# The loads of a value-bias ring move from SyncE's queue to ScalarE's, in a four-layer attention kernel

### What does this kernel compute?

```python
x = L0(x, ctx_2048, ...)          # time mix and channel mix, a scan over the sequence
x = L1(x, ctx_2048, mask, ...)    # attention, 16 heads of 16
x = L2(x, ctx_2048, ...)          # attention over channels
x = L3(x, ctx_2048, ctx_2048, ...)

def _cross_attention(q_in, kv_in, wq, bq, wk, bk, wv, bv, wo, bo, bias_k, bias_v):
    qh = (q_in @ wq + bq).reshape(b, q_len, H, K)
    kh = (kv_in @ wk + bk).reshape(b, t, H, K)
    vh = (kv_in @ wv + bv).reshape(b, t, H, K)
    kh = concat([kh, bias_k]); vh = concat([vh, bias_v])       # one more key and value per head
    weights = softmax(einsum('bqhk,bthk->bhqt', qh, kh) / sqrt(K))
    return einsum('bhqt,bthk->bqhk', weights, vh).reshape(b, q_len, H * K) @ wo + bo
```

### What does the change do?

ScalarE gets a part y of 16 steps, one for each load of value biases, each with the wait for its slot, and issues them on its own queue. SyncE keeps the one store of the biases to DRAM and its wait, and loads only weights from there on (LOADS is the same). The orders of all four compute engines are new; apart from the letter y each has the same letters in another order.

```diff
 TAKE = {
     "tensor":
-        "aaaaakaaaaakkaaaaarkkrarikrekkrerreerkkrkkrkrkskskkfkhfkkhkfkkheffhfhhfkhfhbbkkkkkkkbkkkkkkbkkkbkbbb"
-        "kfkhkkkkkfkkhfhkkkkkkkfkhfkkhkkkfkkkhkkkkqqqllqqllpqvllqpoovqpollvopovokookkkkfkkkkhkkkqqlqlqqllpqvl"
-        "qpollvoqpolvopovooolfhlllllllllllll",
+        "aaaaakaaaaakkaaaaarekrkkkrikrerarrkkrkkrkrerksksekhkfhkfkkefkhkffhfhhfkhfhkbkbkkkkkkkkkkbkkbkkbkbbbk"
+        "fkkhkkkkkfkkhfhkkkkkkkkfhkfhkkkkkfkkhkkkkqqlqlqqllpqvllqpooqvllpovokpovokkookkkkfkkhkkkqqqllqqllqpqv"
+        "llqpovollpovopovooolhflllllllllllll",
     "scalar":
-        "aaaakaaaaakesiaiekakssskefkehfhefewhfhwkwxbxkbxbkbbbwxxwkwfhkxfhxkwfwhwkfxhxwkqwqwqwlxlqqwpllqwvvllp"
-        "xxqvvpqxllvvwxpxvwvxxwkfwhxwqwkqwqxllqwqpwllqvvqxlwplxvvqlxpxlvvpwxvxvxwfhxllll",
+        "aaaakayyaaaaeisayyyeikkayeksssykfyheefhfwhekxfhwykwbykywxbbbbkxbxywkywxfwyhkxfhkwxfhkwxfhwxqwkwqwqll"
+        "qxqlpwqlvvplwqxlxqvvpxllvwvyxpxwvyvxwkwxfhwxqwxkqwqlqwlwqxlplwqvvpqllvqvxxpxllvvpxwxvvxwxhfllll",
     "vector":
-        "aaaaeaaaaaearrrrrkrrrrrrrkrrrrarkssfkhfkfhhffhfhhfhkbbbkbbkbbfhkfhfkhfhkfhfkfhhklklllpllpllvpvvvllpv"
-        "vvvlffhkhlklllpllplvvlplvvlpvvvvlfhfhllll",
+        "aaaaeaaaaaaerrkrrrrrrrkrrrrrrrakrsshkfhffkhffhfhhfhkbbbkbbkbbkfhffhkhfhkfhkfhfhklklllpllpvlvlplvvlpv"
+        "vvvlfhfkhlklllpllpvvllpvvllpvvvvlfhfhllll",
     "gpsimd":
-        "akkedaaarrrrrrrrresswewxxxwwwbbxwxxwwlxlwxwxwwwwwxxxxxwxwxxlwlwxwwwxwwxwxxxxxwllwxx",
+        "akkedaarrarrrrrrressexwwwwxxwbxbwwxxxwllxwwwwwxxwwxxxxwwxxwwllxwwxwxwwwxxxxxxxwllxw",
 }
@@ SyncE
-            def load_vrow(m):
-
-                if m == 0:
-                    sp.wait_ge(s["vb_made"], 1)
-                    load(biases_kept, (biases, vdiff))
-                    sp.wait_ge(biases_kept, 16)
-                if m >= VB_RING:
-                    sp.wait_ge(s["v_read"], m - VB_RING + 1)
-                load(vb_in[m % VB_RING], (vb[:, m % VB_RING, :], biases[m].partition_broadcast(P)))
...
-            load_vrow(0)
+            sp.wait_ge(s["vb_made"], 1)
+            load(biases_kept, (biases, vdiff))
+            sp.wait_ge(biases_kept, 16)
...
-            for m in range(1, SPLIT_PAIR):
-                load_vrow(m)
-                if m + KV_RING - 1 < SPLIT_PAIR:
-                    load_kv(m + KV_RING - 1)
+            for m in range(KV_RING, SPLIT_PAIR):
+                load_kv(m)
...
                 load_half(n, half)
-                kind, m = UNITS[n]
-                if kind == "kv" and half == 1:
-                    load_vrow(m)
@@ ScalarE
+            def part_y():
+
+                for m in range(ALL_PAIRS):
+                    yield f"value biases {m}"
+                    if m == 0:
+                        act.wait_ge(biases_kept, 16)
+                    if m >= VB_RING:
+                        act.wait_ge(s["v_read"], m - VB_RING + 1)
+                    act.dma_start(vb[:, m % VB_RING, :], biases[m].partition_broadcast(P)).then_inc(vb_in[m % VB_RING], 16)
+
```

More of the change, by code:

```diff
@@ L1250, in _ @@
             weave("scalar", {"a": part_a, "i": part_i, "s": part_s, "e": part_e, "b": part_b, "f": part_f, "h": part_h, "k": part_k, "l": part_l,
-                             "q": part_q, "p": part_p, "v": part_v, "w": part_w, "x": part_x})
+                             "q": part_q, "p": part_p, "v": part_v, "w": part_w, "x": part_x, "y": part_y})
         @block.vector
```

### Where does the old version spend its time?

How to read it: one execution, slowest core, us unless ns; L and a number is a source line. 1 busy time by engine, 2 the same in 40 slices (tenths; PEclk the granted TensorE clock), 3 DMA queues, 4 the chain that set the end, 5 groups by cost and what they waited for, 6 DMA issues and landing times.

```text
span 218.2 us, 5480 instructions; the slowest of 8 cores (215.4 to 218.2 us)
## 1 busy us (share of the span) xinstructions
PE 205.4 (94%) x2147; PEld 178.9 (82%) x2147; DVE 130.3 (60%) x275; ACT 120.9 (55%) x270; POOL 98.9 (45%) x95
## 2 busy tenths in 40 slices
PE   7799999999999999998989999989999999887994
PEld 6467776878888898988789998978889999776983
DVE  3549489782976495657632883656448767554400
ACT  2412417046354357649587885674787877454810
POOL 4344344471110644573759354258676264065300
PEclk9999999999998999999999899999999999999998
DMA  6994959334468355434587503356556112641101
GB/s 123 326 278 132 337 118 221 41 87 50 128 175 261 64 129 144 114 112 124 74 158 157 142 3 99 105 126 147 204 141 137 70 51 56 192 142 52 51 0 48
DMA packets 15370, 27.92 MB, mean 128 GB/s; under 512 B 2896, under 2 KB 5856, under 8 KB 15088
## 3 DMA queue, kind: packets, MB, share of 16 engines
q1 hardware_dynamic: 15200, 27.04, 48.4%
q0 software_dynamic: 144, 0.52, 1.0%
HBM read 27.28 MB, written 0.28 MB: 126 GB/s over the span
## 4 chain that ended last, share of the span: by engine, by line
PE 56%; DVE 16%; DMA 8%; ACT 8%; issue 4%; DVEq 3%; POOL 1%; SPq 1%; ACTq 0%
PE ps L473 53%; DMA raw<-in_qow 3%; DMA second_area<-in_ctx 3%; DMA raw<-in_fc 2%; ACT probs L1101 2%; DVE c_lo L1564 2%; ACT v_hi L1115 1%; DVE second_area L1553 1%; DVE r L1549 1%; POOL w_lo L1656 1%; ACT second_area L1115 1%; DVE red L1473 1%; DVE first_area L1333 1%; ACT w_hi L1239 1%; DVE second_area L1503 1%
## 5 line engine op out<-in xcount | busy, mean ns | idle before, releaser
L1656 POOL TENSOR_TENSOR w_lo<-raw,w_hi 128x512 fp32r<-128x512 f32 x54 | 69.1, 1294 | 61.9 <-ACT w_hi L1239 59.1
L1239 ACT CAST w_hi<-raw 128x512 fp32r<-128x512 f32 x54 | 32.8, 625 | 11.7 <-PE ps L473 7.1
L473 PE MATMUL ps<-first_area 128*128 128x256 f32 (+5 forms) x108 | 21.5, 374 | 0.9 <-DVE first_area L1277 0.9
L1564 DVE SCALAR_TENSOR_TENSOR c_lo<-ps,consts_sb,spread 128x256 fp32r<-128x256 f32 x32 | 13.3, 477 | 12.6 <-ACT spread L1225 12.5
L473 PEld LDWEIGHTS ps<-first_area 128*128 128x128 f32 (+4 forms) x108 | 15.9, 185 | 5.3 <-issue 2.8
L1177 ACT COPY kT<-ps 128x512 f32<-128x512 f32 x16 | 9.5, 591 | 19.2 <-PE ps L473 19.1
L1575 POOL TENSOR_TENSOR rs<-mv,minus_half 128x1 f32<-128x1 f32 x14 | 7.8, 559 | 20.9 <-DVE mv L1268 18.4
L1205 ACT ACTIVATE second_area<-ps,consts_sb 128x256 f32<-128x256 f32 x32 | 13.4, 472 | 4.8 <-PE ps L473 4.6
L1624 POOL TENSOR_TENSOR first_area<-first_area 128x512 f32<-128x512 f32 x8 | 10.2, 1272 | 9.8 <-DVE first_area L1333 8.3
L473 PE MATMUL ps<-ctxT,kv_ring 128*128 128x256 f32 x56 | 14.5, 388 | 0.0
L473 PE MATMUL ps<-v_hi,w_hi 128*128 128x256 f32 x80 | 13.9, 295 | 0.6 <-ACT v_hi L1115 0.6
(11 more groups left out here) (185 smaller groups left out, 456.0 us busy)
## 6 DMA issues: line engine op xcount, KB each, us to landing
raw<-in_qow SPq DMA_DIRECT2D x32, 256.0 KB, 4.8
raw<-in_kvw SPq DMA_DIRECT2D x18, 256.0 KB, 6.4
kv_ring<-in_kvw SPq DMA_DIRECT2D x7, 512.0 KB, 5.3
vb<-value_biases SPq DMA_DIRECT2D x16, 128.0 KB, 6.0
raw<-in_fc SPq DMA_DIRECT2D x8, 256.0 KB, 3.5
second_area<-in_sq SPq DMA_DIRECT2D x1, 1024.0 KB, 7.7
first_area<-in_sq SPq DMA_DIRECT2D x1, 1024.0 KB, 10.6
consts_sb<-in_consts SPq DMA_DIRECT2D x1, 834.0 KB, 5.0
```

What stands on the lines that cost most here:

```text
L473: return pe.matmul(out, lhsT, rhs, start=start, stop=stop, **kw)
L1239: act.copy(w_hi[half][:, n % SPLIT_RING], raw_half(n, half)).then_inc(s[f"hi_made_{half}"], 1)
L1564: last = ve.scalar_tensor_tensor(lo, mixed_values[m % 2][:, :, hd, :], col[:, at:at + 1], hi.bitcast(F32), ALU.add, ALU.subtract)
L1656: gp.tensor_tensor(w_lo[half][:, n % SPLIT_RING], raw_half(n, half), w_hi[half][:, n % SPLIT_RING].bitcast(F32), ALU.subtract)\
```

### How long did it take before?

| what | value |
|---|---|
| median of 3 runs | 219.16 us (218.76 to 220.29) |
| the profiled execution: its time | 220.0 us |
| its span on the slowest core (core 2) | 218.2 us |
| spans of the eight cores | 215.4 to 218.2 us |
| TensorE busy | 205.4 us (94%), x2147 |
| VectorE busy | 130.3 us (60%) |
| ScalarE busy | 120.9 us (55%) |
| GpSimd busy | 98.9 us (45%) |
| loads of value biases | x16, 128 KB each, median 6.0 us from issue to landing |

### What was predicted before the run?

TensorE was taken to set the time, busy for 205.4 of 218.2 us. From 219.16 us, plus 1.0 for issues on ScalarE, less 1.5 given back by the new orders, came 218.7 us, between 215.2 and 222.4.

### What happened to the run time?

Slower: a run takes 3.9% more time than it did.

The changed kernel took 228.21 us (226.38 to 229.63) beside 219.72 us for the kernel before: a ratio of 1.039, with an interval of 1.033 to 1.045. On a second chip the same two kernels took 229.79 and 219.53 us, a ratio of 1.046 (1.041 to 1.050). The change costs 8 to 10 us. One of the four executions of the kernel before was a slow one, at 242.15 us; the ratio leaves it out. The span of the slowest core went from 218.2 to 224.6 us in the profiled executions; that of the changed kernel was its quickest, at 226.38 us, so the profiles show 6.4 of the 8 to 10 us.

A forecast was written before the change was run, and what follows sets the result against it.

The forecast's parts named there:

- the direct gain on the path: SyncE's waits for value bias slots, 12.3 us, leave the way of weight loads; claimed gain on the path about 0 us.
- A second step that failed: ScalarE's waits for query weights (2.7 us) and the last layer's (1.9 us) move with its cast order, giving back 1.5 us.
- The waits for GpSimd's low parts: On SyncE, 98.8 us of waits for low parts, which free the slots of raw weights, were to stay.
- The 1.0 us that was forecast for the issues: Sixteen issues add 6.9 us to ScalarE's stream; two or three near the short softmax stages are on the path, about 1 us.
- ten or so: Of ScalarE's sixteen issues, about ten were to fall before 75 us, where TensorE runs through.
- The named way to the other side: ScalarE's issues wait in order for VectorE's reading, holding casts and exponentials: 225 us; chance 0.26 for slower by over 1%.

### Why was the prediction wrong?

The prediction said 218.7 us, no change to speak of; the kernel took 228.2 us beside 219.7, 3.9% more, and 229.8 beside 219.5 on a second chip.

**The main cause.** Two losses of about 4 us each, and both need the new orders. The first is the load of the first value bias. The change moved its issue from 16.1 us, ahead of three loads of 2.9 MB together, to 20.4 us behind them. It landed 11.1 us after its issue where it had taken 2.9, and VectorE, whose new order puts the addition that reads it ahead of the second of eight scans, waited 1.4 to 5.2 us for it on the eight cores of the profiled execution. Issuing that one load two steps earlier on ScalarE took 4.0 of 10.3 us back on the same chip (229.8 to 225.8 us, the kernel before 219.5). Both halves are needed: with the same late load and the old orders the kernel was 0.8% over, and five of eight cores didn't wait. The second loss is in the new orders themselves: with that load early they still cost about 1.9 points, and with all loads back on SyncE the new orders alone were 2.8% over (1.0 to 4.5).

**The clock in it.** TensorE waited for the addition too, 1.0 to 4.7 us, and behind that its granted clock from 30 to 40 us was 0.83 on five cores and 0.66 on one, so part of the stretch ran at the lower level, 1.2 GHz; the eight scans took 0.7 to 2.2 us longer on these six cores than the wait explains, and 0.1 us on the two that stayed at 1.00. With the load early all eight cores were at 1.00 there. The prediction had no term for it.

**The step that failed first:** "No instruction waited for a value bias on arrival. So the direct gain on the path is about 0 us." The measured term is a loss of 4.0 us. The sentence was read from the kernel before and taken over to the one after. It says that the loads were early enough where they stood. The diff moved the first one across three big loads, and both rows were at hand: the row of the tile with the first issue at 16.1 us, and SyncE's large loads right behind it. The two pieces of the diff were judged apart, the loads as harmless and the orders as neutral, while this part of the cost was in their meeting.

**A second step that failed:** the new orders would give back 1.5 us by moving ScalarE's waits for weights. They lose, and the larger of the two waits grew. ScalarE's wait for query weights on the slowest core, before and after:

```profile
ACT w_hi L1239 <- DMA raw<-in_qow: 2.7, 2, 1.6
```

```profile
ACT w_hi L1226 <- DMA raw<-in_qow: 3.9, 3, 1.9
```

Over the eight cores it was 1.3 to 4.0 us before, 2.1 to 5.5 after, and 5.1 to 8.2 with the first value bias early. The wait for the last layer's weights was 0.3 to 1.9 us before; after, it was gone on three cores and 0.2 to 2.3 us on the others. How much of this is on the path no run isolates. In whole time, with no core waiting for a value bias, the new orders and new loads are 2.7% over (2.3 to 3.2), of which the loads with the old orders account for 0.8%; the rest, about 1.9 points or 4 us, is the orders (from runs on two chips, so roughly). Two places of it show in the profiles:

- Steps of keys and values were moved out of the scans' stage into the next. With the early load, the median core takes 16.80 us in the scans instead of 17.84, and 53.59 instead of 51.45 us up to the third layer's softmax. At that point TensorE has done 680 products on core 0, as against 679 on core 7 of the kernel before. One microsecond is won and two are lost. The loads aren't the reason: with the new loads and the old orders up to 103 us that stage took 51.2 us on all eight cores.
- In the tail, TensorE and ScalarE take the second half of the tokens first, though VectorE norms the first half first. That stage takes 21.10 us or more on every core, and 20.07 to 20.12 with the old order behind 103 us. In whole time this could not be told from nothing: put back, it gave 0.3 points within overlapping intervals, and the stage ahead of it got longer.

The tail of the changed kernel on its slowest core: VectorE's norms (L1270) of the two halves, and TensorE's first turn of a half behind them:

```profile
204.36 0.41 DVE L1270 TENSOR_SCALAR second_area<-xres,mv,rs 128x256 f32<-128x256 f32 x1
204.85 0.55 POOL L1572 TENSOR_TENSOR rs<-mv,minus_half 128x1 f32<-128x1 f32 x1 [1.18 <-DVE second_area L1270]
205.51 0.41 DVE L1270 TENSOR_SCALAR second_area<-xres,mv,rs 128x256 f32<-128x256 f32 x1 [0.73 <-POOL rs L1572]
205.97 0.42 PEld L470 LDWEIGHTS ps<-consts_sb,second_area 128*128 128x128 f32 x4 [1.70 <-DVE second_area L1270]
```

The half that starts at 204.36 us is normed by 204.8, and TensorE waits until the other one is done at 205.9.

**What held.** The waits for GpSimd's low parts stayed on SyncE (98.8 before, 108.1 us after), so taking the value biases out of its queue freed nothing. An issue cost 0.33 us at the median on ScalarE, a little less than the 0.43 us on SyncE that the forecast went by. Everything in the moved loads together, the sixteen issues among it, cost 0.8% with the old orders: 1.7 us, with an interval of 0.1 to 3.3. The 1.0 us that was forecast for the issues lies in it, which is no close test. Eight of the sixteen, not ten or so, came before 75 us. The named way to the other side, ScalarE held in order by waits for VectorE's reading, did not occur: no such wait stands in ScalarE's list on any core. The loss came by a way that the prediction did not name.

**What the load met on its way.** The value bias was on a queue of its own, and still took 11.1 us. Its first packet moved 3.4 to 5.0 us after the issue on the eight cores, where it was 1.0 to 2.2 us with the load issued ahead of the three large ones. From then on the engines served both queues: from 25 to 30 us on the slowest core they moved 111 packets of SyncE's queue and 123 of ScalarE's (two value biases), but 880 KB of the one and 123 KB of the other, as a value bias goes in packets of 1 KB. The Trainium skill, DMA: Bandwidth & Descriptors, section Queues, rings and completion order, says that SyncE's and ScalarE's queues are rings on the same 16 DMA engines, and that each engine takes turns between the queues by packets. The trace agrees in both: the numbers of packets are within a quarter of each other on every core (111 to 251 beside 104 to 243), and an equal turn is a small share of the bytes. What fills the first 3.4 to 5.0 us isn't shown.

**What stays open.** With the early load the stage between the two additions took 46.6 us on the median core, where it was 44.8 in the changed kernel and 43.9 before, so part of what the stall's removal gave in the profiled execution is lost again there. TensorE waits in it for a norm of VectorE, 2.0 to 2.5 us on all eight cores; before, that wait was 0.15 us on five cores and on three none. Putting TensorE's filling steps back, with the stall in place, left a wait of 2.6 to 2.8 us and made the stage longer (47.7 us). Which step of the late orders makes it so sensitive was not isolated; neither was the 0.8% of the loads alone split between issue time and the rest.

### What carries over to other kernels?

When a load moves to another queue, look at what was ahead of it and behind it before and after, not only at whether its reader waited in the old trace: a queue of its own doesn't take it past megabytes that are already under way. When a change moves a transfer and the order of its reader at once, price them together, because the slack of one may be what pays for the other. Where work is only moved between two stages, count the instructions up to a common point: equal counts with a later time point at the move itself. And price a stall of TensorE above its length: here the stretch behind it ran at a lower granted clock on six of eight cores, which went with 0.7 to 2.2 us more.

### What did the runs show of the hardware?

- A load of 128 KB on ScalarE's queue, issued 1.3 us behind the last of three loads of 834, 1024 and 1024 KB on SyncE's queue, landed 11.1 us after its issue (9.0 to 12.7 on the eight cores). Issued by ScalarE at 16.0 to 17.5 us, ahead of them, it took 3.0 to 6.8 us on the eight cores; on SyncE's queue at 16.1 to 17.3 us, 2.9 to 5.9.
- While both queues had work, from 25 to 30 us, the DMA engines moved about as many packets of one as of the other (111 and 123 on the slowest core), 880 KB of SyncE's and 123 KB of ScalarE's. A load in small packets gets a small share of the bytes.
- The spread of such a landing over the cores goes into the metric, which takes the slowest: the cores of one execution waited from 1.4 to 5.2 us for the same load.
- Behind TensorE's idle 3.1 us the granted clock on the slowest core of the changed kernel was 0.83 from 30 to 40 us, and 0.50 from 34 to 36, which is the lower level, 1.2 GHz. Over the cores it was 0.83 on five, 0.66 on one and 1.00 on two (idle 1.0 and 2.4 us). In the same stretch of the kernel before it was 1.00 on six cores and 0.93 on two, and 1.00 on all eight with the first load early.
- Over whole executions the clock goes with the time. On the second chip 75 of 80 core spans (ten executions) of the kernel before were at a mean clock of 1.00, with a median of 216.0 us. Of 40 (five executions) of the changed kernel only eight were, with a median of 220.6 us; the slowest core of each of the five was at 0.978 to 0.985 and took 225.7 to 228.4 us. How much of that gap the clock makes, and how much the longer waits that go with it, isn't separated.
